# Graph network, two layers: the sums of finished node tiles move into the edge stages

**Profile.** The page is one execution under the profiler, slowest core; times in us unless marked ns, Lnnn a source line. Parts: engine busy times, 40 slices in busy tenths (PEclk is TensorE's granted clock), DMA queues, the critical chain, the costliest instruction groups (busy, mean ns, idle before and its releaser), DMA issues.

```text
span 2414.7 us, 47246 instructions
## 1 busy us (share of the span) xinstructions
PE 2047.8 (85%) x11139; PEld 1228.9 (51%) x11139; DVE 1364.5 (57%) x4273; ACT 512.9 (21%) x1297; POOL 1578.4 (65%) x1635
## 2 busy tenths in 40 slices
PE   5788888888888888788977988888989889898887
PEld 4343433333334334348875555555555555555586
DVE  5666666666666666661444555555555555555534
ACT  0122212112212122112222222222222222222222
POOL 3777777777777777761105777777777777777700
PEclk9888888888888888876777888888788887878888
DMA  3333333333333333330112222222222222222201
GB/s 125 96 92 92 92 92 92 92 93 92 92 92 92 93 92 92 92 90 15 54 41 67 70 71 70 70 70 70 70 70 71 70 70 70 71 70 70 76 22 41
DMA packets 148462, 184.57 MB, mean 76 GB/s; under 512 B 60181, under 2 KB 105653, under 8 KB 148186
## 3 DMA queue, kind: packets, MB, share of 16 engines
q0 software_dynamic: 77568, 132.49, 21.1%
q1 hardware_dynamic: 70282, 51.70, 7.4%
q10 hardware_dynamic: 592, 0.12, 0.0%
HBM read 175.86 MB, written 8.19 MB: 76 GB/s over the span
## 4 chain that ended last, share of the span: by engine, by line
DMA 26%; PE 21%; issue 19%; POOL 16%; DVE 14%; DVEq 2%; SPq 1%; POOLq 0%; ACTq 0%; ACT 0%
DMA rows<-h_rows,idx 23%; POOL rows L472 16%; DVE prod L651 8%; DMA edge_in<-in_edge 3%; PE ps L554 3%; DVE prod L647 2%; PE ps L530 2%; PE ps L964 2%; PE ps L913 2%; PE ps L544 2%; PE ps L909 1%; PE ps L548 1%; PE ps L968 1%; DVEq L660 1%; PE ps L563 1%
## 5 line engine op out<-in xcount | busy, mean ns | idle before, releaser
L472 POOL DMA_INDIRECT rows<-h_rows,idx x1616 | 1530.1, 947 | 612.2 <-issue 387.8
L647 DVE TENSOR_TENSOR prod<-ps,rows 128x256 f32<-128x256 f32 x808 | 339.7, 420 | 506.4 <-DMA rows<-h_rows,idx 285.9
L651 DVE TENSOR_TENSOR prod<-ps,rows 128x288 f32<-128x288 f32 (+1 forms) x1616 | 574.2, 396 | 0.0
L486 ACT ACTIVATE hidden<-ps 128x128 f32<-128x128 f32 (+1 forms) x808 | 244.6, 329 | 1419.4 <-PE ps L530 546.0
L563 PE MATMUL ps<-sel,stage 128*128 128x96 f32 (+2 forms) x2828 | 426.8, 284 | 82.7 <-DVE acc L664 62.0
L563 PEld LDWEIGHTS ps<-sel,stage 128*128 128x128 f32 (+2 forms) x2828 | 375.2, 192 | 211.0 <-DVE acc L664 98.1
L548 PE MATMUL ps<-weights,hidden 128*128 128x192 f32 x1616 | 444.6, 406 | 31.0 <-DVE prod L651 29.2
L554 PE MATMUL ps<-prod,whot 128*32 128x416 f32 (+1 forms) x3232 | 411.7, 588 | 0.8 <-issue 0.8
L548 PEld LDWEIGHTS ps<-weights,hidden 128*128 128x128 f32 x1616 | 306.9, 225 | 185.4 <-ACT hidden L486 73.5
L664 DVE TENSOR_TENSOR acc<-acc,ps 128x256 f32 (+1 forms) x404 | 156.6, 388 | 266.4 <-issue 255.5
L544 PE MATMUL ps<-weights,hidden 64*128 64x224 f32 x1616 | 288.4, 436 | 14.5 <-DVE prod L651 14.0
(11 more groups left out here) (119 smaller groups left out, 1039.2 us busy)
## 6 DMA issues: line engine op xcount, KB each, us to landing
edge_in<-in_edge SPq DMA_DIRECT2D x101, 256.0 KB
rows<-h_rows,idx POOLq DMA_INDIRECT x1616
edge_in<-in_edge SPq DMA_DIRECT2D x202, 20.0 KB
h_rows<-h_out SPq DMA_DIRECT2D x10, 400.0 KB, 2.7
idx<-in_src SPq DMA_DIRECT2D x202, 4.0 KB
x_rows<-in_x_rows SPq DMA_DIRECT2D x5, 400.0 KB
base_rows<-base SPq DMA_DIRECT2D x5, 400.0 KB, 3.5
x_rows<-base_rows SPq DMA_DIRECT2D x5, 400.0 KB, 3.3
```

What stands on the lines that cost most here:

```text
L472: pool.indirect_dma_start(out=rows[:, q, h], out_offset=None, in_=h_dram[l], in_offset=bass.IndirectOffsetOnAxis(ap=idx[:, par, 2 * q + h: ...
L486: act.activation(hidden[:, q * wide:(q + 1) * wide], hid_ps[:, q * wide:(q + 1) * wide], ACT.Silu, scale=scale).then_inc(e.hidden, 1)
L647: dve.tensor_tensor(prod[:, q, :, 0:2 * S].rearrange("p h (k c) -> p h k c", k=2), w[:, :, 0:2 * S].rearrange("p h (k c) -> p h k c", k=2) ...
L651: ins_ = dve.tensor_tensor(prod[:, q, h, 2 * S:layer.pn].rearrange("p (k i c) -> p k i c", k=layer.k, i=3), spread(w[:, h, 2 * S:layer.wn] ...
```

**Timings so far.**

| | us |
|---|---|
| time, median of 3 runs | 2414.49 |
| profiled execution, its own time | 2416.55 |
| its span | 2414.7 |
| TensorE (PE) busy | 2047.8 (85%) |
| VectorE (DVE) busy | 1364.5 (57%) |
| GpSimd (POOL) busy | 1578.4 (65%) |
| ScalarE (ACT) busy | 512.9 (21%) |
| mean granted clock of TensorE | 0.835 |

**Computes.**

```python
# layer 0
h_s = s @ lin1_ws * a;  h_v = v @ lin1_wv * a              # node projections
w = silu(edge_scalars @ fc_w1) @ fc_w2                     # per edge, w1..w5
es, ev = h_s[edge_src], h_v[edge_src]                      # gathers
mid = products of w, es, ev with e0, e1 (and a cross product)
agg = segment_sum(mid, edge_dst)
pre = x @ sc * a + agg @ lin2 * a                          # the "node sums"
x = layernorm(x + [silu(pre_s[:, :64]), sigmoid(pre_s[:, 64:]) * pre_v])
# layer 1
x1, s_ = two linear mixes of x, each weighted by two node attributes
weight = silu(edge_length_embedded @ W_fc1) @ W_fc2
mid = products of weight, x1[edge_src] with the edge attributes
agg = segment_sum(mid, edge_dst)
out = C_S * s_ + C_X * (agg mixed twice, with three node attributes)
x = layernorm(x + out)
```

**Modification.** The node sums of a tile are computed inside the edge stage, in an iteration that comes at least two iterations after its last expected edge: 23 of the 25 tiles in each stage; the last two follow behind the loop. For that, the loops of TensorE and VectorE are split into runs of three or four iterations with an unrolled iteration between them; the loops of GpSimd, SyncE and ScalarE in the edge stages stay. A check of the sorted destinations sends data for which the schedule would be too early to the general branch. The sums read `acc` directly, without staging copies; `pre`, `gates`, `base` and the results of the last stage lie in parts of `acc` that are no longer used. The node steps are unrolled, the layer norm uses `bn_stats`/`bn_aggr`, and all `xs`/`xv` stay in SBUF after the head. The head's loads are issued in another order, some from ScalarE's queue.

```diff
+    for t in range(n_rows // P):
+        edges_before = -(-(t + 1) * P * n_edges // n_nodes) + 2 * ITER
+        i = max(2, 1 + -(-edges_before // ITER), at[-1] + 1 if at else 2)
...
+        def with_nodes(eng, end, body):
+            for i in range(2):
+                body(i)
+            a = 2
+            for t, i in enumerate(node_at):
+                run(eng, a, i, body)
+                body(i, node=t)
+                a = i + 1
+            run(eng, a, end, body)
...
 # TensorE, edge stage
-            def body(i, last=False):
+            def body(i, last=False, node=None):
                 begun = not isinstance(i, int) or i > 0
                 for slot in range(2):
                     b = 2 * i + slot
                     radial(i, 2 * slot)
+                    if node is not None and slot == 0:
+                        pe.wait_ge(e.added, b - 2)
+                        if l == 1:
+                            wait(pe, n2_read, node)
+                        node_sums(pe, l, node, pre_ps if l == 0 else bank[7][:, 0:2 * D])
+                    if node is not None and slot == 1 and l == 0:
+                        pe.wait_ge(n1_scaled, node + 1)
                     if not general and begun:
                         block_placed(b - 2, slot)
                     radial(i, 2 * slot + 1)
...
 # VectorE, edge stage
                     products(i, 2 * slot)
                     weighted_hot(w, slot, slot, w, iota[:, 0:SUB])
+                    if node is not None and slot == 0 and l == 0:
+                        dve.wait_ge(e.agg, w - 1)
+                        node_rows(dve, l, node, loop_ps, link)
                     if begun:
                         add(w - 2)
                     placement(w, slot)
                     products(i, 2 * slot + 1)
+                if node is not None and l == 1:
+                    node_rows(dve, l, node, loop_ps, link)
...
+        def node_sums(pe, l, t, o):
+            if l == 0:
+                ... (the ten matmuls of tile_sums, on acc)
+            else:
+                ... (the eight matmuls of rows2, on acc)
+        def node_rows(dve, l, t, o, link):
+            if l == 0:
+                dve.wait_ge(n1_tile, t + 1)
+                dve.tensor_scalar(pre[t // NB][:, t % NB], o, row_scale(coef, t, 0), None,
+                                  ALU.mult).then_inc(n1_scaled, 1)
+                return
+            dve.wait_ge(n2_tile, t + 1)
+            ... (three scalar_tensor_tensor into result[t], bn_stats, bn_aggr)
...
 # node steps, TensorE
-                tile_sums(j, range(NB - 1))
-                turn(j - 1)
-                tile_sums(j, range(NB - 1, NB))
-                linears(j - 1, j + 1)
+            for j in range(n_steps):
+                turn(j)
+                linears(j)
...
 # end, VectorE, ScalarE and GpSimd normalise the tiles in place
+                    for t in by_act:
+                        act.activation(result[t], result[t], ACT.Identity, bias=std2[:, 2, t:t + 1],
+                                       scale=std2[:, 1, t:t + 1]).then_inc(n2_out_act, 1)
```

More of the change, by code:

```diff
@@ L129, in gnn_kernel @@
         rel = sb("rel", [P, n_pairs, 4])
-        first = sb("first", [1, n_tiles], I32)
+        first = sb("first", [1, n_pairs], I32)
         shift = sb("shift", [P, n_pairs])
@@ L154, in gnn_kernel @@
         sel = sb("sel", [P, 2, WIN, 4])
-        stage = sb("stage", [P, 3, U0 * P])
-        part = stage[:, 0, 0:2 * L0.pn].rearrange("p (s c) -> p s c", s=2)
+        part = sb("part", [P, 2, L0.pn])
         place = w["place"].rearrange("p (n a) -> p n a", a=4)
[L159 to L168, removed]
+        xs = sb("xs", [S, n_steps, NB * P])
+        xv = sb("xv", [96, n_steps, NB * P])
+        x_rows = sb("x_rows", [P, 2, NB, D])
+        z_all = sb("z", [P, 2, NB, D])
+        z = [z_all[:, s] for s in range(2)]
+        h_out = sb("h_out", [P, NB, D])[:]
@@ L169, in gnn_kernel @@
+        flat_prod = prod[:].rearrange("p q h c -> p (q h c)")
+        flat_rows = rows[:].rearrange("p q h c -> p (q h c)")
+        zz = flat_prod[:, 0:NB * 2 * D].rearrange("p (t c) -> p t c", t=NB)
         zz_s = zz[:, :, 0:2 * S].rearrange("p t (m c) -> p t m c", m=2)
         zz_v = zz[:, :, 2 * S:2 * D].rearrange("p t (m c) -> p t m c", m=2)
[L171 to L174, removed]
@@ L175, in gnn_kernel, with tile_of, unit, step_of @@
-        gates = sb("gates", [P, NB, 96])
+        o = NB * 2 * D
+        tv = flat_prod[0:96, o:o + NB * 2 * P].rearrange("p (t m n) -> p t m n", t=NB, m=2)
+        ts = flat_rows[:, 0:NB * P].rearrange("p (t n) -> p t n", t=NB)
+        def tile_of(t, layer):
+            return acc[:, t * layer.units * P:(t + 1) * layer.units * P]
+        def unit(layer, t, u):
+            return tile_of(t, layer).rearrange("p (n u) -> p n u", u=layer.units)[:, :, u]
+        def step_of(j):
+            return acc[:, j * NB * U0 * P:(j + 1) * NB * U0 * P].rearrange("p (t c) -> p t c", t=NB)
@@ L176, in gnn_kernel @@
+        pre = [step_of(j)[:, :, 0:192] for j in range(n_steps)]
+        gates = [step_of(j)[:, :, 192:288] for j in range(n_steps)]
+        base = []
+        for t in range(n_rows):
+            a = max(t * U0 * P + 288, n_pad * U1)
+            while a + D <= (t + 1) * U0 * P:
+                base.append(acc[:, a:a + D])
+                a += D
+        assert len(base) >= n_rows
+        result = [tile_of(t, L1)[:, 0:D] for t in range(n_rows)]
         coef = sb("coef", [P, n_steps, 3, NB])
@@ L177, in gnn_kernel @@
         am = sb("am", [P, n_steps, 2, NB])
-        stat = sb("stat", [P, 3, NB])
+        moments = sb("moments", [P, NB, 6])
+        stat = sb("stat", [P, NB, 2])
+        std = sb("std", [P, 2, NB])
+        stat2 = sb("stat2", [P, n_rows, 2])
+        std2 = sb("std2", [P, 3, n_rows])
         eps = sb("eps", [P, 1])
@@ L212, in gnn_kernel @@
         banks_cleared = sem("banks_cleared")
-        edges_done = [sem(f"edges_done{l}") for l in range(2)]
-        n0_in = [sem(f"n0_in{p}") for p in range(2)]
+        n0_in = [sem(f"n0_in{j}") for j in range(n_steps)]
         n0_mm = sem("n0_mm")
         n0_out = sem("n0_out")
[L218 to L223, removed]
+        n0_stored = [sem(f"n0_stored{p}") for p in range(2)]
+        n1_x_rows = [sem(f"n1_x_rows{p}") for p in range(2)]
         n1_tile = sem("n1_tile")
@@ L226, in gnn_kernel @@
         n1_gates = sem("n1_gates")
+        n1_summed = sem("n1_summed")
+        n1_var = sem("n1_var")
+        n1_std = sem("n1_std")
         n1_x1 = sem("n1_x1")
@@ L275, in looped, with run @@
                     body(i)
+        def run(eng, a, b, body):
+            if b == a + 1:
+                body(a)
+            elif b > a:
+                with eng.Fori(a, b) as i:
+                    body(i)
+        def with_nodes(eng, end, body):
+            for i in range(2):
+                body(i)
+            a = 2
[4 more added lines that the diff above has]
+            run(eng, a, end, body)
         def spread(ap, axis, n):
@@ L315, in gnn_kernel @@
         ones = setup[0:1, o + 6:o + 6 + P]
+        o += 6 + P
+        bound = setup[0:1, o:o + n_pairs]
+        o += n_pairs
+        late = setup[0:1, o:o + n_pairs]
+        o += n_pairs
+        late_max = setup[0:1, o:o + 1]
+        flag_far = setup[0:1, o + 1:o + 2]
+        flag_late = setup[0:1, o + 2:o + 3]
+        first_i = flat_rows[0:1, 0:n_tiles].bitcast(I32)
         half = n_tiles // 2
-        assert half <= 512 and n_tiles <= ITER and o + 6 + P <= Q * 2 * L0.pn
+        assert half <= 512 and n_tiles <= ITER and o + 3 <= Q * 2 * L0.pn and n_tiles <= Q * 2 * D
         first_bc = [bank[7][:, 0:half], bank[6][:, 0:half]]
-        tables = [(dst_i, ins["dst"]), (first[0:1, :], ins["first"]), (iota[:], ins["iota"]),
-                  (ident[:], ins["ident"]), (attr[:], ins["attr"]), (coef[:], ins["coef"])]
         c0 = INV_SQRT(64) * INV_SQRT(16)
@@ L345, in step_rows, with row_scale @@
             return dram.rearrange("(j t p) c -> j p t c", t=NB, p=P)
[L347 to L394, removed]
+        def row_scale(table, t, m):
+            return table[:, t // NB, m, t % NB:t % NB + 1]
         class Link:
@@ L613, in edge_tensor @@
             mix(0)
-            looped(pe, n_iter - 1, body, first=2)
-            body(n_iter - 1, last=True)
             if general:
+                looped(pe, n_iter - 1, body, first=2)
+                body(n_iter - 1, last=True)
                 every_window(n_pairs - 1, 1)
-            else:
+                pe.wait_ge(e.added, n_pairs * n_win)
+                left = 0
+            else:
+                with_nodes(pe, n_iter - 1, body)
+                body(n_iter - 1, last=True)
                 block_placed(n_pairs - 2, 0)
@@ L621, in edge_tensor @@
                 block_placed(n_pairs - 1, 1)
+                pe.wait_ge(e.added, n_pairs)
+                left = early
+            read = (n1_scaled, n2_read)[l]
```

(214 more changed lines are left out.)

265 lines of the change are left out of this document (97 added, 168 removed).

**Predicted.** The prediction took GpSimd's gathers to set the pace of both edge stages. From 2414 us it took 200 for work leaving the path and added 70 for sums inside the edge stages: about 2285 us, between 2230 and 2350.

**Outcome.** The kernel now needs 8.2% less time.

The kernel takes 2216.43 us (median of 4 runs, 2213.35 to 2222.42) against 2414.67 us before: a ratio of 0.9178 (95% interval 0.9156 to 0.92), 198 us less. The forecast was 2285 us, with 2230 as its lower bound.

A forecast was written before the change was run, and what follows sets the result against it.

The forecast's parts named there:

- The step that GpSimd sets the pace: In both edge stages, 808 gathers of 947 ns plus about 0.30 us issue each take about 1008 us a stage.
- What goes away: Time removed from the path in the middle node stage, last stage and head: together about 200 us.
- The node stage: Between the edge stages, 167 + 40 us falls to an estimated 105 us: 100 us less.
- the last stage: Behind the second edge stage, 102 us and 13 more fall to perhaps 25 us: 90 us less.
- the charge for sums inside the edge stages: Sums of 23 tiles per edge stage, absorbed only in part: 2 us a first-stage tile, 1 us a second-stage, about 70 us.
- the room: TensorE's spare time in the edge stages, some 160 and 114 us, against sums of 115 and 84 us: just within.
- The head: Before the first edge stage, matmuls start earlier, which may give 12 of its 44 us.

**Why the prediction was wrong, term by term.**

**The main cause** of the 198 us is that 23 of 25 tiles of each layer are summed beside the gathers of the edge stages, where they cost 10 us in all (7.1 and 2.9), and no longer between and behind them, where 110.8 and 99.1 us went. With the sums put behind the loops and the rest of the change kept (but for the last normalisation, which VectorE then did alone, in 6.91 us), the kernel took 2404.5 us, and the stretch between the edge stages was 205.9 us, as before the change (205.0).

**What limits the edge stages.** The step that GpSimd sets the pace, with 1.25 us for each gather, held: 1018.9 and 1013.0 us for 808 gathers each, against 1011.8 and 1010.1.

**What goes away.** The node stage was said to lose 100 us and the last stage 90; they lost 110.8 and 99.1. The mechanism held: two tiles, five steps and a store remain, and at the end two tiles, the normalisation and the stores. In the sum these two steps were 20 us too small.

**The step that failed: the charge for sums inside the edge stages.** The prediction charged 2 us for a tile of the first stage and 1 us for one of the second, 70 us in all, since "a burst of 5 us can be absorbed only in part". A sum held TensorE for 4.5 us in the first stage (mean of 23, from its first matmul to the next other one) and cost 0.3 us there (7.1/23); in the second stage it held it for 3.5 us and cost 0.1 (2.9/23). That is 60 us of the 69 by which the forecast was too high. Two things were missing from the step; the first is shown by an experiment, the second in part argued.

First, the burst is smaller than the lead of the gathers. At the start of a tile's sum, at 519.6 us, GpSimd was at the gathers of quarter 181 of the edges, and VectorE had begun the product of quarter 179; with four row buffers, GpSimd thus had one to two quarters of 2.5 us to go before it needed a product that wasn't done. With the sums of every second tile computed twice, and those of the others left out but for two matmuls, a burst lasted 9.2 us; GpSimd stood still for 3.0 to 4.5 us behind each of the 12 bursts, behind one at full clock too, and the first stage lost 36 us, 3.0 us a burst. So the idea that a burst can be too long for the buffers was right, but the limit of the first stage lies between 4.5 and 9.2 us, and the bursts of this change are below it. In the second stage even bursts of 7.1 us cost only 0.4 us each in that run.

Second, the room was priced at the old clock. TensorE's own edge work became shorter when sums were mixed in: 798 us in the first stage against 849 before, as the granted clock went from 0.85 to 0.90; in the second, 841 against 899, from 0.82 to 0.89. The windows of the kernel after show what such a fall looks like (length, busy us by engine, granted clock before the last two columns):

```profile
494.00:501.60 7.60, 7.24 (x52) 3.61 (x50) 5.28 (x18) 1.99 (x6) 5.67 (x6) 1.00 0.28 74
501.60:503.10 1.50, 0.04 (x2) 0.00 (x0) 1.25 (x4) 0.00 (x0) 1.18 (x2) 1.00 0.54 184
503.10:506.60 3.50, 3.49 (x10) 0.70 (x10) 1.97 (x6) 0.45 (x2) 2.61 (x3) 0.51 0.26 70
506.60:511.00 4.40, 4.04 (x35) 2.26 (x31) 2.90 (x10) 1.54 (x4) 3.46 (x4) 1.00 0.28 69
```

TensorE waits for edge features for 1.5 us, then works at half clock, 1.2 GHz, and then at 2.4 GHz again. The Trainium skill, page "TensorE: Matmul & The Clock Gate", section "What's actually happening", states that the clock is set by how busy the engine has lately been; these four rows agree. A TensorE that has tiles to sum runs into fewer such waits. In the first stage it waited for edge features 81 times, 91.6 us in all, before the change; 74 times and 86.4 us with the sums behind the loops; and after the change, in the same view:

```profile
PE ps L556 <- DMA edge_in<-in_edge: 55.2, 45, 1.9
```

At the old clock, 849 us of edge work and 104 us of sums (23 x 4.5) would have left some 59 of the 1012 us; what the gathers would have lost then was not tried. But the little that the sums did cost came where the clock was low. In the first stage of the changed kernel GpSimd has six waits of more than 0.35 us. The four longest, 1.44 to 2.84 us, stand behind the only four of the 23 sums that met a stretch of more than 10 us at half clock, or its end; they hold 6.2 of the 7.1 us, counted without the usual 0.30 us. The longest:

```profile
855.10:861.50 6.40, 6.40 (x29) 6.13 (x27) 1.54 (x5) 0.00 (x0) 4.86 (x6) 0.50 0.24 65
...
865.15 0.94 POOL L498 DMA_INDIRECT rows<-h_rows,idx  x1 [2.84 <-DVE prod L750]
```

That the clock rose with the sums is shown in three kernels (0.86, 0.90 and 0.90 in the first stage, 0.82, 0.89 and 0.94 in the second, with no sum, one and two); that it rose because the waits became fewer is argued from the rows and was not tried by itself. One place doesn't fit so simple a cause. In the run with bursts of two tiles TensorE was busy for 7.25 of 7.30 us, and the clock fell to half all the same:

```profile
492.50:499.80 7.30, 7.25 (x32) 6.97 (x33) 2.79 (x9) 0.00 (x0) 5.47 (x7) 1.00 0.36 100
499.80:506.60 6.80, 6.80 (x27) 4.62 (x30) 2.10 (x6) 0.00 (x0) 2.55 (x3) 0.50 0.21 49
```

**The head.** The prediction gave it 12 us, since matmuls would start earlier. It gained 0.2 us. The timeline of the changed kernel shows two instructions that began almost together:

```profile
1.86 22.24 POOL L923 MEMSET acc<- 128x1024 f32 x25
...
2.19 22.34 DVE L1043 CAST hidden<-rows 1x808 f32<-1x808 int32 x1 [0.39 <-DMA rows<-in_first]
```

VectorE's cast of one row of 808 numbers lasts as long as GpSimd clears `acc`, and TensorE waits for it: its first node matmul starts at 27.57 us (25.79 before the change), and the 25 tiles keep it until 60 us. The Trainium skill, page "SBUF — State Buffer", section "Who interferes with whom", states that casts, copies and tensor_scalar of VectorE can contend with GpSimd for a port that one of them holds alone; the long cast agrees with it. Where the sums stood behind the loops, the clearing came earlier and the race went the other way:

```profile
2.26 1.06 DVE L1043 CAST hidden<-rows 1x808 f32<-1x808 int32 x1 [0.45 <-DMA rows<-in_first]
...
7.21 17.48 DVE L1053 CAST prod<-prod 128x808 f32<-128x808 int32 x1 [2.43 <-DMA prod<-in_dst]
```

The first cast took 1.06 us, a later one took the wait, and the first gather began at 59.8 us, 5 us sooner. TensorE's node matmuls did start earlier there, at 6.37 us, but after two of the five steps it stood still until VectorE had read the results:

```profile
35.21 0.66 PE L994 MATMUL ps<-weights,xs 64*128 64x64 f32 x2 [15.91 <-DVE h_out L1080]
```

So the order of the loads could give the head little while the clearing stood beside VectorE. A head without the clearing was not tried.

**The sum.** The terms that missed add up: 60 us for the charge, 11 and 9 us for the two stages, less 12 us for the head, 68 us of the 69 between 2285 and 2216. The head's miss hid a part of the others.

**What to carry to other kernels.**

Look in a stage for the engine that sets the pace and for what the others have left beside it: work that stands between stages may cost almost nothing there, if one piece of it is no longer than the lead that the buffers give the pacing engine (pieces of 3.5 and 4.5 us were carried here at 0.1 and 0.3 us each, while pieces of 9.2 us cost 3.0 us each in the first stage). Past that the price rises fast: the sums cost 7 us in the first stage, and with each computed twice, in pieces of 9.3 us, 101 us more. How much spare time the loaded engine must keep beside that was not told apart. Removing copies and unrolling loops beside the engine that is busy anyway gave only 12 us of the 198, so see first which wait ends last.

**What the runs showed of the hardware that was not expected.**

More work made TensorE's old work faster: 798 us after against 849 before for the same edge matmuls of the first stage, at granted clocks of 0.90 and 0.85. Waits for edge features became fewer (45 against 81), and in one place a wait of 1.5 us was followed by 3.5 us at half clock; that this is the cause is argued, not shown, and in another run the clock fell to half after 7.25 us of work in 7.30. And an instruction of VectorE on one partition can last 22.34 us, over 25 instructions of GpSimd in a row, where it took 1.06 us in a kernel in which the same race went the other way.
